# Layer norm's inverse deviation by logarithm and exponential on ScalarE

**Profiler page.** The page is one execution under the profiler, slowest core; times in us unless marked ns, Lnnn a source line. Parts: engine busy times, 40 slices in busy tenths (PEclk is TensorE's granted clock), DMA queues, the critical chain, the costliest instruction groups (busy, mean ns, idle before and its releaser), DMA issues. The chain is left out here.

```text
span 1115.3 us, 53970 instructions; the slowest of 8 cores (1097.0 to 1115.3 us)
## 1 busy us (share of the span) xinstructions
PE 1051.9 (94%) x21790; PEld 875.2 (78%) x21790; DVE 845.7 (76%) x2891; ACT 881.0 (79%) x1726; POOL 834.3 (75%) x1163
## 2 busy tenths in 40 slices
PE   7989899999999999999999999999999999999995
PEld 7767778887878887778888877778787788887774
DVE  6867677888788789778878877868887877887632
ACT  5777788887888887778888878888788788888731
POOL 4758687788788778778878877868887777887642
PEclk9999899999999999999999999999999999999999
DMA  3477787888788888877888888878797878886773
GB/s 84 118 179 178 178 214 197 212 219 198 195 218 205 213 210 205 205 195 200 211 209 216 212 207 194 212 185 209 206 214 197 216 183 205 219 210 176 193 184 98
DMA packets 266218, 216.92 MB, mean 194 GB/s; under 512 B 103410, under 2 KB 238066, under 8 KB 265972
## 3 DMA queue, kind: packets, MB, share of 16 engines
q1 hardware_dynamic: 180724, 192.24, 67.7%
q10 hardware_dynamic: 85248, 21.24, 9.5%
HBM read 93.07 MB, written 82.58 MB: 157 GB/s over the span
## 5 line engine op out<-in xcount | busy, mean ns | idle before, releaser
L352 POOL TENSOR_TENSOR wgt<-prob,total 128x144 f32<-128x144 f32 x512 | 221.2, 464 | 105.3 <-DVE total L620 105.3
L440 ACT ACTIVATE kmask<-ps 32x360 f32<-32x360 f32 x512 | 238.1, 465 | 25.6 <-PE ps L713 20.0
L776 PE MATMUL ps<-turned,vd 128*32 128x72 f32 x8192 | 203.6, 238 | 7.9 <-issue 5.7
L776 PEld LDWEIGHTS ps<-turned,vd 128*32 128x32 f32 x8192 | 164.9, 148 | 30.5 <-issue 11.9
L713 PE MATMUL ps<-xn,wqk_s 128*128 128x360 f32 x512 | 180.7, 476 | 2.4 <-ACT vnat L430 0.4
L654 DVE TENSOR_TENSOR xres<-ps,xres 108x512 f32<-108x512 f32 (+1 forms) x128 | 70.5, 551 | 135.8 <-PE ps L824 135.8
L762 PE MATMUL ps<-cst,wgt 128*128 128x128 f32 x1024 | 169.6, 288 | 1.6 <-POOL wgt L352 1.2
L419 ACT ACTIVATE qbd<-ps,cst 128x480 f32<-128x480 f32 x256 | 159.0, 676 | 3.2
L326 POOL TENSOR_TENSOR gn_rstd<-gn_var,minus_half 128x4 f32<-128x4 f32 x128 | 129.7, 1013 | 37.6 <-DVE gn_var L588 31.3
L745 PE MATMUL ps<-kmask,qbd 128*30 128x60 f32 x8192 | 142.3, 220 | 10.8 <-issue 10.7
L366 POOL TENSOR_TENSOR ln_rstd<-ln_var,minus_half 108x12 f32<-108x12 f32 x64 | 145.3, 2270 | 4.8 <-DVE ln_var L639 4.8
(11 more groups left out here) (52 smaller groups left out, 1781.9 us busy)
## 6 DMA issues: line engine op xcount, KB each, us to landing
turned<-flat SPq DMA_DIRECT2D x256, 144.0 KB, 4.1
o_scr<-att SPq DMA_DIRECT2D x128, 288.0 KB, 4.1
canvas<-o_scr SPq DMA_DIRECT2D x64, 576.0 KB, 5.8
vd<-v_scr SPq DMA_DIRECT2D x512, 64.0 KB, 3.1
v_scr<-vnat SPq DMA_DIRECT2D x64, 360.0 KB, 5.3
xin<-in_x ACTq DMA_DIRECT2D x192, 108.0 KB
out_y<-xres SPq DMA_DIRECT2D x64, 324.0 KB
cst<-in_consts SPq DMA_DIRECT2D x1, 131.0 KB, 3.3
```

Of the source, the lines that this page charges most:

```text
L352: ins = nc.gpsimd.tensor_tensor(view(wgt[j], 0, P, w * PAIRS * P + hh * KEYS + 2 * w, (BLOCK, 16), (5, 3), (1, 3)), view(prob[j], 0, P, hh ...
L440: ins = nc.scalar.activation(kmask[j][n * 32:n * 32 + 32, n * QCOLS:(n + 1) * QCOLS], ps[n * 32:n * 32 + 32, KB:KB + QCOLS], ACT.Copy)
L776: ins = nc.tensor.matmul(view(ps, 64 * e + 32 * hp, 32, OB + a * 4 * NT, (16 * NT, 2), (1, 4 * NT)), view(vd[s % VRING], 0, P, at, (VREST, ...
```

**Old kernel.**

| what | value |
| --- | --- |
| time, median of 3 runs | 1118.97 us (1116.58 to 1131.48) |
| profiled execution: time; span of the slowest core | 1117.65 us; 1115.3 us |
| spans of the 8 cores | 1097.0 to 1115.3 us |
| TensorE matmul busy | 1051.9 us, 94% |
| TensorE weight load busy (overlaps) | 875.2 us, 78% |
| ScalarE busy | 881.0 us, 79% |
| VectorE busy | 845.7 us, 76% |
| GpSimd busy | 834.3 us, 75% |
| GpSimd's power of the layer norm (64) | 145.3 us |
| ScalarE's table loads for GELU (30) and for the exponential (29) | 38.5 and 37.2 us |

**Reference program.**

```python
# x: (8192, 9, 9, 64) float32, channels last; every layer sees each image alone
n = group_norm(x, groups=32, eps=1e-5)
qkv = einsum('bhwc,oc->bhwo', n, w_qkv)             # 4 heads of 16
# 16 overlapping 3x3 windows (stride 2) of each 9x9 image
attn = softmax(q @ k.T * 16**-0.5 + bias)           # 9x9 in each window and head
canvas = scatter_add(windows of attn @ v)           # back to 9x9, 64 channels
h1 = einsum('bhwc,oc->bhwo', canvas, w1) + b1       # 32 channels a pixel
mu, var = mean(h1, -1), var(h1, -1)
h1 = (h1 - mu) * rsqrt(var + 1e-5) * ln_g + ln_b    # the layer norm of this change
out = x + einsum('bhwc,oc->bhwo', gelu(h1), w2) + b2
```

**Modification.** VectorE instead of ScalarE evicts the norm's input from PSUM, adding the centred bias. The constant `blocks` becomes a 128x128 matrix of 1/32 within each group of 32 partitions, so that one product of the squares gives the variance already spread over the channels. ScalarE then computes ln(var + 1e-5) and exp(-0.5 of that), behind the first Q evictions of an iteration; VectorE multiplies by the result. The epsilon addition, GpSimd's power and widening, and the transposes are gone. The table sets of ScalarE are now loaded by name: GELU's ahead of the GELUs, the one with logarithm and exponential right behind them.

```diff
-        blocks = cst[:, 0:4]
+        blocks = cst[:, 0:P]
...
-            def pixel_rstd(s):
-                pool.wait_ge(ln_var_ready, s + 1)
-                nc.gpsimd.tensor_tensor(ln_rstd[0:PART, :], ln_var[0:PART, :], minus_half[0:PART, 0:PARTS * 4],
-                                        ALU.pow).then_inc(ln_rstd_ready, 1)
-
-            def widen_rstd(s):
...
-                if runs(t - LAG_HID):
-                    pixel_rstd(t - LAG_HID)
-                    widen_rstd(t - LAG_HID)
...
+            def pixel_rstd(s):
+                act.wait_ge(var_done, s + 1)
+
+                after(act, ln_scaled, s)
+                nc.scalar.activation(ln_rstd[:, :], ps[:, HB:HB + HCOLS], ACT.Ln, bias=ln_eps[:, :]).then_inc(ln_logged, 1)
+                act.wait_ge(ln_logged, s + 1)
+                nc.scalar.activation(ln_rstd[:, :], ln_rstd[:, :], ACT.Exp, scale=-0.5).then_inc(ln_rstd_ready, 1)
...
                 for s in leaving(t):
-                    if s >= NSTEP - 2:
+                    if s >= NSTEP - 2 or s % 2 == 0:
+                        nc.scalar.preload_act_table_set("gelu_and_others")
                         gelu(s)
-                    elif s % 2 == 0:
-                        gelu(s)
-                        gelu(s + 1)
+                        if s < NSTEP - 2:
+                            gelu(s + 1)
+                        nc.scalar.preload_act_table_set("natural_log_exp_and_others")
                 if runs(t - LAG_PROJ):
                     copy_v(t - LAG_PROJ, 0)
-                if runs(t - LAG_HID):
-                    copy_hid(t - LAG_HID)
...
                 if runs(t - LAG_PROJ):
                     copy_k(t - LAG_PROJ, 0)
                     copy_q(t - LAG_PROJ, 0)
+                if runs(t - LAG_HID):
+                    pixel_rstd(t - LAG_HID)
...
-            def pixel_var(s):
-                dve.wait_ge(var_done, s + 1)
-                nc.vector.tensor_scalar(ln_var[0:PART, :], ps[0:PART, VAR_AT:VAR_AT + PARTS * 4], 1e-5, None,
-                                        ALU.add).then_inc(ln_var_ready, 1)
+            def copy_hid(s):
+                dve.wait_ge(hid_done, s + 1)
...
+                after(dve, ln_scaled, s)
+                after(dve, hid_squared, s)
+                nc.vector.tensor_scalar(hid[:, :], ps[:, HB:HB + HCOLS], b1_mid[:, :], None, ALU.add).then_inc(hid_copied, 1)
...
                 if runs(t - LAG_SCORE):
                     shift(t - LAG_SCORE, 0)
+                if runs(t - LAG_HID):
+                    copy_hid(t - LAG_HID)
                 if runs(t):
                     group_stats(t, 0)
...
             def variance(s):
                 pe.wait_ge(hid_squared, s + 1)
-                for n in range(PARTS):
-                    ins = nc.tensor.matmul(ps[0:PART, VAR_AT + 4 * n:VAR_AT + 4 * n + 4], hid_sq[:, n * PART:(n + 1) * PART],
-                                           blocks, start=True, stop=True)
-                ins.then_inc(var_done, 1)
-
-            def spread_rstd(s):
...
+                nc.tensor.matmul(ps[:, HB:HB + HCOLS], blocks, hid_sq[:, :], start=True, stop=True).then_inc(var_done, 1)
...
-                        if r == 3 and runs(t - LAG_HID):
-                            keep_awake(BEFORE_SPREAD, t - NSTEP, XT)
-                            spread_rstd(t - LAG_HID)
```

More of the change, by code:

```diff
@@ L96, in build_windowed_attention @@
         act_hid = [sb(f"act_hid{q}", HCOLS) for q in range(2)]
-        ln_var = sb("ln_var", PARTS * 4)
-        ln_rstd = sb("ln_rstd", PARTS * 4)
-        ln_wide = sb("ln_wide", PARTS * P)
+        ln_rstd = sb("ln_rstd", HCOLS)
+        ln_eps = sb("ln_eps", 1)
         ident = sb("ident", P)
-        minus_half = sb("minus_half", PARTS * 4)
+        minus_half = sb("minus_half", PAIRS)
         wqk_s = sb("wqk_s", 2 * P)
@@ L105, in build_windowed_attention @@
         cst = sb("cst", consts.shape[1])
-        blocks = cst[:, 0:4]
-        order = [cst[:, 4 + w * P:4 + (w + 1) * P] for w in range(2)]
-        head_scale = [cst[:, 4 + 2 * P + h:5 + 2 * P + h] for h in range(2)]
+        blocks = cst[:, 0:P]
+        order = [cst[:, (1 + w) * P:(2 + w) * P] for w in range(2)]
+        head_scale = [cst[:, 3 * P + h:3 * P + h + 1] for h in range(2)]
         bias_s = sb("bias_s", UNIT)
@@ L126, in build_windowed_attention @@
         QB, KB = BANK, VK
-        VAR_AT = HB + HCOLS
         weights_in = sem("weights_in")
@@ L179, in build_windowed_attention @@
         var_done = sem("var_done")
-        ln_var_ready = sem("ln_var_ready")
+        ln_logged = sem("ln_logged")
         ln_rstd_ready = sem("ln_rstd_ready")
-        ln_wide_ready = sem("ln_wide_ready")
-        ln_spread = sem("ln_spread")
         ln_scaled = sem("ln_scaled")
@@ L318, in _ @@
             nc.gpsimd.memset(nought[:, :], 0.0).then_inc(halves_ready, 1)
+            nc.gpsimd.memset(ln_eps[:, :], 1e-5).then_inc(halves_ready, 1)
             for j in range(2):
                 nc.gpsimd.memset(kmask[j][:, :], 0.0).then_inc(k_zero, 1)
-            pool.wait_ge(halves_ready, 2)
+            pool.wait_ge(halves_ready, 3)
             def group_rstd(s, j):
@@ L461, in copy_av @@
                                      view(ps, 0, P, OB, (1, NT), (16 * NT, 2), (NT, 16)), ACT.Copy).then_inc(av_copied[r], 1)
[L463 to L470, removed]
             def load_x(s, n):
@@ L537, in _ @@
                     load_x(s, n)
-            act.wait_ge(halves_ready, 2)
+            act.wait_ge(halves_ready, 3)
+            nc.scalar.preload_act_table_set("natural_log_exp_and_others")
             for j in range(2):
@@ L635, in sum_canvas @@
                 add(GRID, 2 * KI, (KJ, 2), (WINS, 8), (1, WINS - GRID)).then_inc(canvas_summed, 1)
-            def pixel_var(s):
-                dve.wait_ge(var_done, s + 1)
-                nc.vector.tensor_scalar(ln_var[0:PART, :], ps[0:PART, VAR_AT:VAR_AT + PARTS * 4], 1e-5, None,
-                                        ALU.add).then_inc(ln_var_ready, 1)
+            def copy_hid(s):
+                dve.wait_ge(hid_done, s + 1)
+                if s == 0:
+                    dve.wait_ge(setup, NSETUP)
+                after(dve, ln_scaled, s)
+                after(dve, hid_squared, s)
+                nc.vector.tensor_scalar(hid[:, :], ps[:, HB:HB + HCOLS], b1_mid[:, :], None, ALU.add).then_inc(hid_copied, 1)
             def scale_hid(s):
-                dve.wait_ge(ln_spread, s + 1)
+                dve.wait_ge(ln_rstd_ready, s + 1)
                 after(dve, gelu_done, s - 1)
-                nc.vector.tensor_tensor(hid_sc[s % 2][:, :], hid[:, :], ps[:, HB:HB + HCOLS], ALU.mult).then_inc(ln_scaled, 1)
+                nc.vector.tensor_tensor(hid_sc[s % 2][:, :], hid[:, :], ln_rstd[:, :], ALU.mult).then_inc(ln_scaled, 1)
             def add_y(s, u):
@@ L668, in iteration @@
                     add_y(s, 0)
-                if runs(t - LAG_HID):
-                    pixel_var(t - LAG_HID)
                 if runs(t - LAG_SCORE):
@@ L858, in iteration @@
                         if r == 1 and runs(t - LAG_HID):
+                            keep_awake(BEFORE_SPREAD, t - NSTEP, XT)
                             variance(t - LAG_HID)
@@ L908 @@
     row = np.arange(P)
-    blocks = (row[:, None] // HID == np.arange(4)[None, :]) / HID
+    blocks = (row[:, None] // HID == row[None, :] // HID) / HID
     consts = [blocks]
```

**Outcome.** Run time went up by 1.4%.

The changed kernel takes 1131.99 us (median of 4, 1131.36 to 1132.51), beside 1117.78 us for the kernel before on the same chip: ratio 1.0141, 95% interval 1.0106 to 1.0176. It is 14 us slower.

The account below looks back on a forecast made before the run. The prediction took TensorE to bound the steady state. A pair of steps costs 1.28 - 0.50 - 0.2 = +0.6 us, about 30 pairs 18 us, less about 2 us in the draining: 1135 us, range 1108 to 1150.

Parts of the forecast that it names:

- TensorE sets the pace: Steady state: TensorE's matmuls stand nearly end to end, so only removing TensorE work or making TensorE wait counts.
- ScalarE was just in time at this eviction: V eviction before Q and K: it ended at 610.43, TensorE was done at 610.44, so ScalarE had no slack.
- the 0.50 us of the transposes: Transposes spreading the deviation: 0.50 us a step saved, lost in the V wait in one step of each pair, kept in the other.
- 1.28 less 0.2: GELU iterations: Q and K start about 1.28 us later for the return load; the undelayed exponential returns perhaps 0.2 us.
- the 0.6 us predicted: Sum for a pair of steps: 1.28 - 0.50 - 0.2 = +0.6 us, over about 30 pairs 18 us.
- The path of that 0.50 us: Where the transposes' saving arises: 0.50 us saved just before the wait for the V eviction, at 604.04.
- the exponential, no longer held up by the load, gives 0.2 us back: ScalarE's exponential: with the return load moved earlier, it is no longer delayed, which returns perhaps 0.2 us a pair.
- ScalarE's waits absorb the extra 0.5 us of logarithm and exponential: ScalarE behind the Q evictions: about 0.5 us more work, absorbed by its waits for the V product.
- the variance stays about level: TensorE's variance: six instructions of 41.6 us in all become one product, estimated at 0.6 us a step.
- the draining takes back 2 us: End of the kernel: the shorter chain in the draining takes back about 2 us.
- The way to the other side: Waiting iteration recovers the early load's cost, leaving the transposes' 32 us: about 1088 us; faster by over 2% had chance 0.11.
- VectorE's new eviction costs nothing: VectorE takes the eviction in exchange for the 12-column addition; idle before the first output addition, so no cost expected.

**Why the prediction was right, and where its terms were not.**

The main cause of the loss is one instruction's place. ScalarE reloads the table with the exponential once in every two steps, 1283 ns each time. The change puts this load ahead of the first V eviction, ScalarE's copy of V out of PSUM, and TensorE may start Q and K only after that eviction. TensorE's waits for it grew from 0.3 to 41.0 us a core. With this load alone put back in its old place the changed kernel took 1115.14 us (0.9955 of the kernel before, where the whole change has 1.0141). With this load alone moved early in the kernel before, it took 1141.56 us (1.0214). By these ratios the load's place costs 21 and 24 us. The change as a whole lost less, 14 us; it also takes 16.8 us of matmul time from TensorE, in the mean of the cores.

The prediction, 1135 us, had this cause and came within 3 us, but part of that is luck, as several of its terms missed in opposite directions. Below, a GELU iteration is every second one, in which ScalarE computes the GELUs of two steps, and the hidden product is TensorE's product that makes the layer norm's input.

- **That TensorE sets the pace, and that ScalarE was just in time at this eviction:** right. In GELU iterations the stretch from the hidden product to the first Q and K grew from 2.48 to 4.09 us by the median, and in the other iterations it stayed (2.21 and 2.22). The Trainium skill (ScalarE: Activation LUTs, "What ACT_TABLE_LOAD costs") gives a load as about 1283 ns and a drain of about 1380 ns beside it. The trace agrees on the first: the loads have a mean of 1283 ns. It shows no drain: the load begins at 583.70, where the GELUs end at 583.69, and the V eviction follows at 585.00, 0.02 us after the load. The measured sum decides, 1.28 us a switch.
- **That the 0.50 us of the transposes is lost in that wait in the GELU iterations and kept in the others:** not shown, and near in its sum by luck. In the mean of all cores, between 130 and 1000 us, the others fell by 0.91 us (16.37 to 15.46 us from one second Q and K to the next). But with the load alone moved early, and the transposes still in place, they already fell by 0.60 us, to 15.77. GELU iterations grew by 1.55 us (16.19 to 17.74), where the prediction had 1.28 less 0.2. A pair of iterations so became 0.64 us longer, beside the 0.6 us predicted, because both terms were too small and the misses cancel.
- **The path of that 0.50 us** was not the one described either. Ahead of the hidden product both kinds of iteration kept only 0.2 us by the median (5.84 to 5.66), since VectorE's canvas additions got slower, from 366 to 572 ns. GpSimd without its old work weighs the attention earlier, and now does so at the very time of these additions. With the old work put back on spare data the additions took 375 ns and the stretch was 5.35 us, the 0.49 us that the transposes should give. No run shows that this makes the kernel faster: with the load late and the two operations on ScalarE left out, putting the work back brought the additions from 574 to 382 ns and the time from 1096.72 to 1097.68 us.
- **That the exponential, no longer held up by the load, gives 0.2 us back:** wrong. The stretch from the first to the second Q and K was 7.55 us in GELU iterations and became 7.62; with the load alone moved early it stayed 7.55.
- **That ScalarE's waits absorb the extra 0.5 us of logarithm and exponential:** true only beside the early load, which makes TensorE late as well; there TensorE waited 1.3 us a core for the attention eviction behind them. With the load back in its place, these two operations delay that eviction in GELU iterations. TensorE waits 16.1 us a core for it, and that kernel falls from 0.9955 to 0.9761 of the kernel before, about 20 us, when the two are left out.
- **That the variance stays about level:** nearly. The one product took 45.8 us in all, 0.72 us a step where 0.6 was estimated, and the six small ones had taken 41.6.
- **That the draining takes back 2 us:** wrong in sign. From the last Q and K to the end the cores took a mean of 70.3 us, and 68.3 before.
- **The way to the other side, 1088 us if the waiting iterations recovered the early load's cost:** they did not. With the load alone moved early the GELU iterations, which wait, grew by 1.38 us; it was the others that fell, by 0.60. The price was wrong as well. Without the load's cost 1115 us remain. The two operations on ScalarE were the next limit, and without them it is 1097 us.
- **That VectorE's new eviction costs nothing:** no run shows a cost of it. What VectorE did suffer came from GpSimd's new timing.
- **What was not in the sum:** the waits put down to "issue", for which the profile shows no releaser, fell from 26.0 to 7.7 us a core while the waits for V rose. Against these 18.3 us stand 16.5 us more of waiting for the canvas and 8.7 us more in the Q and K and the output products, with the granted clock at the lower of its two levels for 48.4 us a core instead of 26.7. That such terms cancel in part is luck.

What made the "issue" waits shrink is open. They also shrank, from 26.0 to 16.9 us, when the early load alone was added to the kernel before.

**What to carry to other kernels.**

Where an in-order engine feeds the bottleneck, a table load belongs behind the last eviction that the bottleneck waits for, and ahead of the first operation that needs it. The first place where the set could be loaded is not the same thing. When work leaves an engine that isn't the limit, look at what it will do earlier, and which operations of a neighbour it will then run beside. An engine's slack has to be read again after each edit: two operations that hardly held up a late TensorE (1.3 us of waits a core) cost about 20 us once TensorE was on time.

**What the runs showed of the hardware.**

- VectorE's canvas additions and GpSimd's weighing slow each other when they run at once. In the changed kernel three additions and four weighings overlap:

```profile
564.51 1.66 DVE L611 TENSOR_TENSOR canvas<-canvas 128x288 f32<-128x288 f32 x3
```

```profile
564.20 2.29 POOL L349 TENSOR_TENSOR wgt<-prob,total 128x144 f32<-128x144 f32 x4
```

  Before, the same three additions took 0.84 us and four weighings 1.7 us, at different times. The Trainium skill (SBUF — State Buffer, "Who interferes with whom") says that a VectorE instruction with two inputs in SBUF contends with a GpSimd instruction that reads SBUF. The trace agrees: both have two inputs there, and both grow.
- Waits seem to cost more than their length, through the clock. With GpSimd's old work put back into the changed kernel, TensorE's waits for V were 1.57 us on average on the slowest core (45.4 us in 29) against 1.37 us (35.7 us in 26) in the changed kernel. On that core, after a wait of 1.78 us for V that ended at 560.57 and one of 1.70 us for the canvas that ended at 576.99, the granted clock read 0.59 (561 to 564 us) and 0.50 (579 to 582 us), the lower of the two levels (1.2 of 2.4 GHz) for most or all of the stretch. After the 1.73 us wait of the changed kernel at 585.73 it stayed at 1.00 (586 to 588). So the clock doesn't fall after every wait of this length, and that the longer waits made it fall more often is argued from this order, not shown. Between 100 and 1000 us, all cores together, it fell 45 times in the changed kernel and 105 times with the work back.
- The added GpSimd work made that kernel about 19 us slower than the changed one by the ratios (1.0314 against 1.0141), though its canvas additions were faster (375 against 572 ns). TensorE's waits did not grow (88.0 us a core, against 90.0). Its Q and K and output products, the same in number, took 13.9 us a core more, and the span grew by a mean of 12.9 us: the cost came through TensorE's clock.
